# A feed-forward kernel with adapters on one core: Pool's dequantisation of the last weights starts at another point

## The edit

Pool waits for `wd_loed` to reach 2, which VectorE raises when the low parts of blocks 0 and 1 of the down weights are written, where it waited for `wl_loed` to reach 2, which VectorE raises when the low parts of the tail's weights are written. Nothing else differs.

```diff
             for p in range(PAIRS):
                 gather(wl_raw[KL:P, p, :], b_dn, rows[0:Q, p:p + 1], bd_landed)
 
-            pool.wait_ge(wl_loed, 2)
+            pool.wait_ge(wd_loed, 2)
             pool.wait_ge(wq_landed, 16)
             for k in range(KT):
                 nc.gpsimd.tensor_copy(wq_val[:, k, :], wq_int[:, k, :]).then_inc(wq_floated, 1)
```

## What the kernel has to compute

```python
def lora_add(base, inp, A, B):
    Ab = A[layer_idx][lora_indices]
    Bb = B[layer_idx][lora_indices]
    t = jnp.einsum('bri,bni->bnr', Ab, inp)
    return base + jnp.einsum('bor,bnr->bno', Bb, t) * SCALE
gate = lora_add(jnp.einsum('bnh,fh->bnf', x, W_gate), x, A_gate, B_gate)
up = lora_add(jnp.einsum('bnh,fh->bnf', x, W_up), x, A_up, B_up)
act = jax.nn.silu(gate) * up
down = lora_add(jnp.einsum('bnf,hf->bnh', act, W_down), act, A_down, B_down)
...
w = weight_q.astype(jnp.float32).reshape(out_f, n_groups, group_size)
w = (w - zero_point[:, :, None]) * scale[:, :, None]
w = w.reshape(out_f, in_f)
...
x = x + jnp.einsum('bsi,oi->bso', down, w) + bias
```

## The kernel as it stood

| | before |
|---|---|
| time, median of 3 | 229.83 us (229.66 to 230.22) |
| the profiled execution: its own time | 229.73 us |
| the profiled execution: span | 228.0 us |
| granted TensorE clock | 1.0 of full speed |
| busy: TensorE / VectorE / ScalarE / Pool | 222.9 / 141.8 / 101.8 / 56.4 us |
| TensorE's share of the chain that ended last | 93% |

### One profiled run, no edit

One profiled execution on the slowest core, in us unless ns is written; L12 is line 12 of the kernel. 1 busy time (PEld: TensorE's weight loads), 2 busy tenths in 40 slices (PEclk: granted clock), 3 DMA queues, 4 the chain that ended last, 5 costly groups with the idle time before them and its releaser, 6 DMA issues.

```text
span 228.0 us, 2906 instructions
## 1 busy us (share of the span) xinstructions
PE 222.9 (98%) x1102; PEld 188.6 (83%) x1102; DVE 141.8 (62%) x202; ACT 101.8 (45%) x153; POOL 56.4 (25%) x54
## 2 busy tenths in 40 slices
PE   8999999999999999999999999997999999999995
PEld 7889988888878888888888888886888888888884
DVE  3977779999896969696966727778411701112222
ACT  5861976876455656564646334635211601110000
POOL 3387778000000000000000230059290004920000
PEclk9999999999999999999999999999999999999999
DMA  6978628930002020202000181761803007401222
GB/s 199 401 234 244 209 84 257 252 121 0 0 3 92 0 95 0 92 0 92 3 1 0 44 255 30 271 233 14 287 0 115 0 0 222 151 0 72 110 97 92
DMA packets 9278, 24.91 MB, mean 109 GB/s; under 512 B 1392, under 2 KB 2288, under 8 KB 9136
## 3 DMA queue, kind: packets, MB, share of 16 engines
q1 hardware_dynamic: 7216, 18.62, 24.4%
q0 software_dynamic: 1616, 5.83, 8.8%
q10 hardware_dynamic: 432, 0.27, 0.4%
HBM read 22.62 MB, written 2.10 MB: 108 GB/s over the span
## 4 chain that ended last, share of the span: by engine, by line
PE 93%; DVE 3%; ACT 2%; issue 0%
PE gate_ps L1015 16%; PE up_ps L1015 13%; PE up_ps L1087 11%; PE gate_ps L1087 9%; PE gate_ps L946 4%; PE up_ps L946 4%; PE up_ps L1120 4%; PE gate_ps L1120 3%; PE td_ps L931 3%; PE td_ps L1120 2%; PE td_ps L972 2%; PE td_ps L970 2%; PE gate_ps L1023 2%; PE td_ps L979 2%; PE up_ps L1023 2%; DVE td_a L841 2%
## 5 line engine op out<-in xcount | busy, mean ns | idle before, releaser
L352 POOL DMA_INDIRECT wl_raw<-in_b_dn,rows x4 | 3.9, 966 | 89.9 <-PE up_ps L1023 89.0
L647 DVE SCALAR_TENSOR_TENSOR b_stack<-b_hi,lo_rows,b_raw 96x1024 fp32r<-96x1024 f32 x11 | 14.0, 1276 | 2.8 <-ACT b_hi L425 2.8
L853 DVE TENSOR_TENSOR dt_lo<-gate_ps,dt_hi 128x512 fp32r<-128x512 f32 x4 | 2.7, 687 | 20.0 <-ACT dt_hi L579 20.0
L389 POOL TENSOR_TENSOR res<-res,bias_t 128x512 f32<-128x512 f32 x8 | 10.0, 1294 | 20.2 <-DMA res<-in_x 20.2
L425 ACT CAST b_hi<-b_raw 96x1024 fp32r<-96x1024 f32 x11 | 11.5, 1047 | 6.2 <-DMA b_raw<-in_b_early,rows 4.8
L539 ACT CAST act_hi<-silu 128x512 fp32r<-128x512 f32 x7 | 4.3, 620 | 19.8 <-DVE silu L800 19.8
L579 ACT CAST dt_hi<-gate_ps 128x512 fp32r<-128x512 f32 x4 | 2.3, 587 | 22.1 <-PE gate_ps L1100 22.1
L694 DVE TENSOR_TENSOR wd_lo<-wd_raw,wd_hi 128x1280 fp32r<-128x1280 f32 x4 | 6.9, 1734 | 7.1 <-ACT wd_hi L459 7.1
L1087 PE MATMUL up_ps<-act_hi,wd_hi 128*128 128x512 f32 x40 | 9.8, 391 | 0.0
L1087 PE MATMUL gate_ps<-act_hi,wd_hi 128*128 128x512 f32 x40 | 9.8, 390 | 0.0
L1087 PE MATMUL up_ps<-act_lo,wd_hi 128*128 128x512 f32 x40 | 9.7, 389 | 0.0
(11 more groups left out here) (255 smaller groups left out, 639.5 us busy)
## 6 DMA issues: line engine op xcount, KB each, us to landing
q_raw<-in_w_sum SPq DMA_DIRECT2D x7, 512.0 KB, 3.4
wd_raw<-in_w_dn SPq DMA_DIRECT2D x4, 640.0 KB, 3.9
x_raw<-in_x_t SPq DMA_DIRECT2D x8, 256.0 KB, 4.1
zs_in<-in_zs SPq DMA_DIRECT2D x4, 512.0 KB, 6.5
res<-in_x SPq DMA_DIRECT2D x8, 256.0 KB, 4.5
out_y<-res SPq DMA_DIRECT2D x7, 256.0 KB, 2.0
w_raw<-in_w_gu SPq DMA_DIRECT2D x3, 512.0 KB, 5.6
wq_int<-in_wq SPq DMA_DIRECT2D x1, 1024.0 KB, 4.9
```

What stands on the lines that cost most here:

```text
L352: nc.gpsimd.indirect_dma_start(out=dst, out_offset=None, in_=table, in_offset=bass.IndirectOffsetOnAxis(ap=at_row, axis=0)).then_inc(lande ...
L389: nc.gpsimd.tensor_tensor(res[:, n, :], res[:, n, :], bias_t[:, :], ALU.add).then_inc(biased, 1)
L647: nc.vector.scalar_tensor_tensor(out=b_stack[0:KL, :, j, :], in0=b_hi[0:KL].bitcast(F32), scalar=lo_rows[0:KL, 0:1], in1=b_raw[0:KL, :, j, :],
```

## Measured

New time over old: 0.9946, so faster.

| | before | after |
|---|---|---|
| time, median of 10 runs each | 229.82 us | 228.66 us |
| ratio to before | | 0.9946, 95% interval 0.992 to 0.9971 |
| profiled execution: its own time / span | 229.73 / 228.0 us | 228.33 / 226.6 us |
| busy: TensorE / VectorE / ScalarE / Pool | 222.9 / 141.8 / 101.8 / 56.4 us | 222.8 / 138.1 / 101.9 / 52.5 us |

A forecast was written before the change was run, and what follows sets the result against it. TensorE was taken to bound this stretch, with one 1.3 us gap waiting for act_lo. Removing it gave 229.83 - 1.3 = 228.5 us, between 228.1 and 229.1; faster 0.9, within 0.3% 0.08, slower 0.02.

The forecast's parts named there:

- the 1.3 us of the wait: TensorE's one gap, at the second down-projection tail waiting for act_lo, goes: 1.3 us off 229.83 us.
- The price on the chain: Pool's dequantisation slows VectorE's second-half mask multiplications, act_lo subtraction by 2.8 us; 1.3 sets the end, 1.5 becomes slack.
- What Pool does afterwards: Pool's dequantisation starts near 156, works 14 us plus zs waits, ends near 171 or 172, ahead of ScalarE's wq_val reads.
- The slowed operations: VectorE's dt_lo and third wd_lo, which Pool now slows, have several microseconds to spare.
- The danger that was named: Pool ends after 177, holding back ScalarE's dt_hi copies and last down tiles: about 231 us, 5 us room; slower 0.02.

## Looking back

### Why the prediction was right

**The main cause.** Pool's 128x512 operations and VectorE's operations with both operands in SBUF (the on-chip memory that the engines share) take turns, each waiting for the other's to end. Before the change, Pool's dequantisation ran beside the short chain that makes the down adapter's rows for the second half of the tokens, and stretched it by 3.1 us (mask multiplications 2.83 instead of 0.76 us, act_lo subtraction 1.70 instead of 0.69). TensorE, which bounds the rest of this stretch, reached the second tail 1.3 us ahead of act_lo, the low part of the adapter rows that this tail multiplies. With Pool started 7 us later act_lo is there 1.8 us ahead of TensorE, and that wait, the only one of TensorE behind 135 us, is gone. Shown from both sides: six additions on unused memory at the old time, with the dequantisation left late, brought the wait back (1.4 us) and the time too (ratio to the kernel before 1.0016, interval 0.9994 to 1.0039). So neither the data of the dequantisation nor its loads can be blamed. Nor can its late start: with Pool started 15.9 us later than in the changed kernel, and no additions, the time was 228.2 us, 0.9907 of the kernel before.

**The time.** The prediction took away the 1.3 us of the wait and came to 228.5 us; measured were 228.66 us, a difference of 1.16 us, with 0.7 to 1.8 us inside the interval. The traces are finer: the span from TensorE's first adapter matmul of the down projection (at 136 us) to the end shrank from 91.95 to 90.43 us, by 1.5 us. So the mechanism was right and the term of 1.3 us was 0.2 too small; that the forecast lies within 0.2 us of the median owes something to the scatter of the runs. The missing 0.2 us stand in TensorE's rows. The listed wait counts from the end of the matmul before it, 155.68, but the next matmul starts 0.17 us ahead of such an end where nothing holds it: from start to start it was 1.70 us before and 0.23 after, 1.47 us less. The first matmul behind the gap was followed after 0.19 instead of 0.12 us, which makes 1.5. With one of the four k tiles of the dequantisation left at the old place it was the same: a listed wait of 0.3 us, 0.5 us of span.

**The price on the chain** (how much later Pool made act_lo) was put at 2.8 us and was 3.1. The step that was off: the first act_lo (0.94 us) was taken as undisturbed, but Pool's first cast already lay beside it, from 149.18 to 149.79; undisturbed it takes 0.69. It did not matter, since of the 3.1 us only the 1.5 us by which TensorE was held set the end; the rest is act_lo's new slack.

**What Pool does afterwards.** Forecast was a start near 156 and an end at 171 or 172, with 14 us of work and some waits for the zs loads (zero points and scales); it ran from 156.02 to 170.54. The waits didn't come: before, Pool had stood idle for 1.45 and 4.50 us until zs had landed, and after, zs was there each time. That is why a start 6.8 us later gave an end 0.4 us earlier. The slowed operations have time in hand: VectorE's subtraction for the third block of down weights (wd_lo) took 1.97 instead of 1.49 us and nobody waited for it. Its subtractions on the results of the down projection (dt_lo) were expected to be slowed and weren't: they took 0.69 us right beside a Pool subtraction; one of their operands lies in PSUM, the memory that TensorE writes to.

**The danger that was named**, late dequantised weights (wq_val) that hold back ScalarE's copies of the down projection's results, and with them the last down tiles, with 5 us of room, was wrong in its mechanism. With Pool started 15.9 us later still, wq_val was done at 186, the copies came up to 8.1 us late, and the span from that first adapter matmul was the same 90.4 us. The tiles of the last block write to the PSUM banks that block 0 had left long before, and the products with the dequantised weights start only behind 200 us. What that start does come close to is another path: the load of the fourth block of weights is queued behind the zs loads, which wait for Pool. The high part of these weights was ready at 186.06, 1.3 us before TensorE used it.

**How the turns are seen.** A VectorE operation of 512 columns that began beside a Pool addition ended 0.54 to 0.55 us behind that addition's end, twice in a row, and a Pool subtraction that began behind a VectorE one took 2.49 instead of 1.30 us. The Trainium skill, "SBUF — State Buffer", section "Who interferes with whom", says that a VectorE instruction with two SBUF inputs contends with a GpSimd (Pool) instruction that reads SBUF. It calls this an exclusive lock. A VectorE instruction with at most one SBUF input, outside the modes that use two ports, does not contend by it. The traces agree: a subtraction with one input in PSUM took 0.69 us right beside Pool, and one with both inputs in SBUF 1.97 instead of 1.49 us. The same section says that a DMA does not contend with a compute engine; no run here moved a load by itself, but six additions without any load of their own gave the full loss.

### What to carry to other kernels

An operation that takes longer than its twin on the same shape is a wait that the lists of waits don't show; look for what ran on Pool at that moment. Where Pool has time to spare, its work can be placed: put its SBUF work where VectorE does PSUM-reading work or nothing, and keep it off short VectorE chains that the limiting engine waits for. Where it can't be moved, short Pool operations hurt less than long ones, and how late the work may come is found from its first reader and from the loads queued behind it.

### What the runs showed of the hardware that was not expected

- The loss goes by operations and not by Pool's busy time. A chain of short VectorE operations pays one turn each: two mask multiplications that take 0.76 us together took 2.83 us beside Pool additions of 1.3 us, and 1.47 us beside Pool casts of the same tile size (0.61 us each undisturbed).
- It cuts both ways. In the kernel before, both engines lost: VectorE's busy time fell by 3.7 us and that of Pool's dequantisation from 15.4 to 13.9 us once most of the overlap was gone.
- Who comes first goes on undisturbed: with Pool started as soon as act_lo was written, wd_lo (VectorE, 128x1280), begun 0.16 us ahead of Pool's subtraction, took its plain 1.49 us, and the subtraction took 2.49 instead of 1.30.
